# TensorE decides once whether maxima are needed; in masked layers the projection's turns and some of VectorE's work move

## The diff under test

TensorE's program after the first projection is written twice, behind one branch: once with the maxima in it and once without. In masked layers the turns are at steps 2, 6, 9 and 11, not 1, 4, 7 and 10, and the 12 pieces of a projection fill rounds 0 to 2 entirely, so that round 3 has none. VectorE masks what is due at a turn before most of the work there, and its normalising, reducing and root steps move to other steps. GpSimd takes the third (low) part of queries and keys, in every layer, and the kept normalised rows `h0_all`. The decision itself is one comparison on the larger of two bounds.

```diff
-TURNS = {True: (1, 4, 7, 10), False: (1, 5, 9, 13)}
+TURNS = {True: (2, 6, 9, 11), False: (1, 5, 9, 13)}
...
+IN_MASKED_ROUNDS = (("X", 0), ("Q0", 0), ("Q1", 0), ("V", 0), ("X", 1), ("Q0", 1), ("Q1", 1), ("QT", 0), ("KT", 0), ("V", 1),
+                    ("QT", 1), ("KT", 1))
...
-        fills = {(0, 1): ("X", k, 0), (0, 2): ("Q0", k, 0), (0, 3): ("Q1", k, 0), (1, 0): ("V", k, 0), (1, 1): ("X", k, 1),
-                 (1, 2): ("Q0", k, 1), (1, 3): ("Q1", k, 1), (2, 0): ("V", k, 1), (2, 1): ("QT", k, 0), (2, 2): ("KT", k, 0),
-                 (3, 0): ("QT", k, 1), (3, 1): ("KT", k, 1)}
+        if LAYERS[cycle // B][1]:
+            kinds = [(kind, k, a) for kind, a in IN_MASKED_ROUNDS]
+            fills = {divmod(n, 4): what for n, what in enumerate(kinds)}
...
 # TensorE
-                with pe.If(over_limit[0 if causal else 1]):
...
-                        if what and what[0] == "KT" and what[2] == 1:
+                        if large and what and what[0] == "KT" and what[2] == 1:
                             maxima(what[1], (s["exp_done"], u + 1))
...
-            maxima(0)
-            attend(0)
...
+            def rest_of(large):
...
+                if large:
+                    maxima(0)
+                attend(0, large)
+                end_stage(pe, 1)
+                experts(B - 1, large)
+                end_stage(pe, 2)
+                attend(1, large)
+                end_stage(pe, 3)
+                experts(CYCLES - 1)
+
+            with pe.If(over_limit):
+                rest_of(True)
+            with pe.Else():
+                rest_of(False)
...
 # VectorE
-                    dve.wait_ge(s["t_free"], n + 1)
-                    v.tensor_copy(part[MID], rest[:, :]).then_inc(s["split_step"], 1)
-                    dve.wait_ge(s["split_step"], 2 * m + 2)
-                    v.tensor_tensor(part[LO], rest[:, :], part[MID], ALU.subtract).then_inc(s["qs_ready"], 1)
...
+            def split(what):
...
+                v.tensor_copy(QS[k % 2][:, w, MID, a * GW:(a + 1) * GW], rest[:, m % 2, :]).then_inc(s["split_step"], 1)
...
-                        if turns(r, n) is not None:
-                            work_before(cycle, hg, turns(r, n))
-                            work(cycle, hg, turns(r, n))
-                        if n:
+                        if projects and hg in (1, 2) and n == (4 if causal else 9):
+                            root_half(cycle + 1, hg - 1)
+                        if causal and turn == 0:
+                            mask(r, 2)
+                            mask(r, 3)
+                        if turn is not None:
+                            work(cycle, hg, turn)
+                        if n and not (causal and n in (2, 3)):
                             mask(r, n)
-                        if n == 2 and r > first * HGS:
+                        if turn is not None:
+                            work_after(cycle, hg, turn)
+                        if n == divides_1 and r > first * HGS:
                             divide(r - 1, 1)
...
 # GpSimd
+            def copy_rows(k):
+
+                pool.wait_ge(s["rows_ready"], k + 1)
+                for t in range(TB * (k % B), TB * (k % B) + TB):
+                    ins = nc.gpsimd.tensor_scalar(h0_all[:, t, :], x_all[:, t, :], cl["rstd"][:, t, :], cl["nmr"][:, t, :],
+                                                  ALU.mult, ALU.add)
+                ins.then_inc(s["h0_ready"], 1)
+
+            def low(k, a):
+
+                for w in range(2):
+                    m = 4 * k + 2 * a + w
+                    pool.wait_ge(s["split_step"], 2 * m + 2)
+                    of = QS[k % 2][:, w, :, a * GW:(a + 1) * GW]
+                    nc.gpsimd.tensor_tensor(of[:, LO, :], rest[:, m % 2, :], of[:, MID, :], ALU.subtract).then_inc(s["qs_ready"], 1)
```

More of the change, by code:

```diff
@@ L81 @@
 SEMS = ("hn_ready", "t_ready", "t_free", "rows_ready", "squares_ready", "reduced", "v_ready", "log_done", "root_ready",
-        "root_used", "ri_ready", "scaled", "turned", "rope_made", "nq_ready", "qs_ready", "sh_ready", "yT_ready", "small",
+        "root_used", "ri_ready", "scaled", "turned", "rope_made", "nq_ready", "qs_ready", "h0_ready", "sh_ready", "yT_ready", "small",
         "s_ready", "exp_done", "masked", "pv_done", "o_turned", "rc_done", "split_step")
@@ L177, in fills_of @@
         k = cycle + 1
-        fills = {(0, 1): ("X", k, 0), (0, 2): ("Q0", k, 0), (0, 3): ("Q1", k, 0), (1, 0): ("V", k, 0), (1, 1): ("X", k, 1),
-                 (1, 2): ("Q0", k, 1), (1, 3): ("Q1", k, 1), (2, 0): ("V", k, 1), (2, 1): ("QT", k, 0), (2, 2): ("KT", k, 0),
-                 (3, 0): ("QT", k, 1), (3, 1): ("KT", k, 1)}
+        if LAYERS[cycle // B][1]:
+            kinds = [(kind, k, a) for kind, a in IN_MASKED_ROUNDS]
+            fills = {divmod(n, 4): what for n, what in enumerate(kinds)}
+        else:
+            fills = {(0, 1): ("X", k, 0), (0, 2): ("Q0", k, 0), (0, 3): ("Q1", k, 0), (1, 0): ("V", k, 0), (1, 1): ("X", k, 1),
+                     (1, 2): ("Q0", k, 1), (1, 3): ("Q1", k, 1), (2, 0): ("V", k, 1), (2, 1): ("QT", k, 0), (2, 2): ("KT", k, 0),
+                     (3, 0): ("QT", k, 1), (3, 1): ("KT", k, 1)}
     if B <= cycle - 1 < 2 * B:
@@ L247, in build @@
         red8 = sb("red8", [P, P])
-        rest = sb("rest", [P, GW])
+        rest = sb("rest", [P, 2, GW])
         QS = [sb(f"QS{k}", [P, 2, 3, T], BF16) for k in range(2)]
@@ L259, in build @@
         bound = sb("bound", [P, 2])
-        over = sb("over", [P, 2, 2], I32)
+        largest = sb("largest", [P, 1])
+        over = sb("over", [P, 1], I32)
         gain_at = sb("gain_at", [P, D])
@@ L429, in _ @@
         def _(pe):
-            over_limit = []
             t_free = s["t_free"]
@@ L479, in maxima @@
                 causal = LAYERS[k // B][1]
-                with pe.If(over_limit[0 if causal else 1]):
[L481 to L492, removed]
-                            for t in range(TB):
[L494 to L512, removed]
@@ new lines, in maxima @@
+                for signal, value in read:
+                    pe.wait_ge(signal, value)
+                with pe.Fori(0, HGS) as hg:
+                    for h in range(HH):
+                        n = done + HH * hg + h
+                        pe.wait_ge(m["staged"], n + 1)
+                        for w in range(2):
+                            for t in range(TB):
+                                ins = nc.tensor.transpose(PS[0:D, 2 * w + t // G, (t % G) * P:(t % G + 1) * P],
+                                                          head_qk[:, w, t, :], ident[:, :])
+                        ins.then_inc(m["transposed"], 1)
+                        pe.wait_ge(m["copied"], n + 1)
+                        for t in range(TB):
+                            if t >= 1:
+                                pe.wait_ge(m["max"], TB * n + t)
+                            for c in range(CH):
+                                on = causal and t // G == c
+                                ins = nc.tensor.matmul(PS[:, 4 + c, :], head_T[:, t * P:(t + 1) * P],
+                                                       head_T[:, T + c * GW:T + (c + 1) * GW], start=True, stop=not on)
+                                if on:
+                                    ins = nc.tensor.matmul(PS[:, 4 + c, t % G * P:(t % G + 1) * P], ident_bf[:, :],
+                                                           later[:, :], start=False, stop=True)
+                            ins.then_inc(m["scores"], 1)
+                        pe.wait_ge(m["max"], TB * n + TB)
@@ L514, in values @@
+                k_th = done // H + 1
+                pe.wait_ge(m["hi"], 2 * (done + H))
+                turned = PS[0:2 * H, 0:2, :].bitcast(BF16)
+                for t in range(TB):
+                    ins = nc.tensor.transpose(turned[:, 0, t * P:(t + 1) * P],
+                                              SHt[:, t, :, :, :].rearrange("p a b c -> p (a b c)"), ident_bf[:, :])
+                ins.then_inc(m["sh_turned"], 1)
+                pe.wait_ge(m["sh_copied"], k_th)
             def values(r, n):
@@ L546, in scores, with attend @@
                 ins.then_inc(s["s_ready"], 1)
-            def attend(run):
+            def attend(run, large):
                 first, end = plan.run_units[run]
@@ L560, in attend, with experts @@
                             fill(what)
-                        if what and what[0] == "KT" and what[2] == 1:
+                        if large and what and what[0] == "KT" and what[2] == 1:
                             maxima(what[1], (s["exp_done"], u + 1))
-            def experts(k):
+            def experts(k, large=False):
                 s = ffn_sems[k]
@@ L618, in beside @@
                         fill((BESIDE[g, place][:-1], B, int(BESIDE[g, place][-1])))
-                    if k == B - 1 and (g, place) == max(BESIDE):
+                    if large and k == B - 1 and (g, place) == max(BESIDE):
```

(139 more changed lines are left out.)

1 line of the change is left out of this document (removed).

## The program it belongs to

```python
def _L0_attn_ref(x, wq, wk, wv, wproj, g_rms):        # "at"
    q, k, v = projections of x, (B, T, H, 8)
    q, k = rope(rms(q)), rope(rms(k))
    attn = softmax(q @ k.T * scale + 1.0)
    return (attn @ v) @ wproj.T

def _L0_ffn_ref(x, ...):                              # "f0", "f1"
    h = _rms(x, n1_w)
    q, k, v = _rms(heads(wq), qn_w), _rms(heads(wk), kn_w), heads(wv)
    scores = where(causal, q @ k.T * 8 ** -0.5, -inf)
    ao = (softmax(scores) @ v) @ wo.T                 # first 32 columns set to 0
    x = x + ao
    xf = _rms(x, n2_w); the best 2 of 4 experts, weighted   # first 32 columns set to 0
    return x + moe

x = x + 0.5 * _L0_ffn_ref(_layernorm(x), ...)
x = x + _L0_attn_ref(_layernorm(x), ...)
x = x + 0.5 * _L0_ffn_ref(_layernorm(x), ...)
```

## Baseline

| | us |
|---|---|
| time, median of 3 (1664.51 to 1668.15) | 1664.78 |
| the profiled execution's time | 1666.19 |
| its span | 1664.0 |
| PE (TensorE) busy in it | 1470.3 |
| ACT (ScalarE) busy | 1277.4 |
| DVE (VectorE) busy | 864.7 |
| POOL (GpSimd) busy | 181.1 |

### One profiled run, no edit

How to read it: one execution, slowest core, us unless ns; L and a number is a source line. 1 busy time by engine, 2 the same in 40 slices (tenths; PEclk the granted TensorE clock), 3 DMA queues, 4 the chain that set the end, 5 groups by cost and what they waited for, 6 DMA issues and landing times.

```text
span 1664.0 us, 27377 instructions
## 1 busy us (share of the span) xinstructions
PE 1470.3 (88%) x10368; PEld 547.8 (33%) x10368; DVE 864.7 (52%) x2290; ACT 1277.4 (77%) x1590; POOL 181.1 (11%) x269
## 2 busy tenths in 40 slices
PE   3588888798999998999999999989797979899999
PEld 2122212123666561212222222222221222256666
DVE  6676757444556761342252343336766664455453
ACT  0487878796565547999999999998787879765664
POOL 4010202000000220220220210101010110000000
PEclk8698989898999998999999999999998999999999
DMA  4322232310000012131121131131323133000000
GB/s 155 113 72 85 80 89 64 104 45 1 1 0 1 20 60 67 25 99 45 42 82 46 42 95 33 46 101 45 109 56 100 51 106 85 1 7 14 7 14 13
DMA packets 67603, 92.45 MB, mean 56 GB/s; under 512 B 6128, under 2 KB 43248, under 8 KB 67312
## 3 DMA queue, kind: packets, MB, share of 16 engines
q1 hardware_dynamic: 67440, 90.25, 18.7%
HBM read 48.55 MB, written 41.68 MB: 54 GB/s over the span
## 4 chain that ended last, share of the span: by engine, by line
PE 48%; ACT 21%; issue 14%; DVE 13%; DMA 2%; POOL 1%; SPq 0%; ACTq 0%; DVEq 0%; POOLq 0%
ACT probs L730 20%; PE PS L599 15%; PE PS L529 12%; PE PS L544 7%; PE PS L611 6%; PE PS L448 3%; DVE probs L1063 2%; PE PS L453 1%; DVE oT L1027 1%; DVE QS L977 1%; DVE probs L1060 1%; DVE red L915 1%; PE PS L583 1%; DVE QS L975 1%; DMA q_rows<-QS 1%
## 5 line engine op out<-in xcount | busy, mean ns | idle before, releaser
L730 ACT ACTIVATE probs<-PS 128x1024 f32<-128x1024 f32 (+2 forms) x1152 | 1028.6, 1047 | 129.0 <-PE PS L544 124.1
L529 PE MATMUL PS<-probs,V 128*9 128x512 f32 (+3 forms) x5120 | 602.8, 542 | 68.9 <-DVE probs L1063 34.4
L544 PE MATMUL PS<-EQ,EK 64*128 64x512 bf16 (+3 forms) x2560 | 397.7, 360 | 79.7 <-DMA EK<-k_rows 28.7
L544 PEld LDWEIGHTS PS<-EQ,EK 64*128 64x128 bf16 x2560 | 102.0, 94 | 581.0 <-ACT probs L730 453.0
L764 ACT ACTIVATE probs<-PS 128x512 f32<-128x512 f32 x208 | 122.0, 597 | 144.2 <-PE PS L599 143.7
L1060 DVE TENSOR_TENSOR probs<-probs,seen 128x512 f32<-128x512 f32 (+1 forms) x148 | 93.1, 640 | 164.4 <-ACT probs L730 164.4
L1027 DVE STREAM_TRANSPOSE oT<-PS 128x512 f32<-128x512 f32 x96 | 68.7, 715 | 209.3 <-PE PS L529 209.3
L529 PEld LDWEIGHTS PS<-probs,V 128*9 128x9 f32 x5120 | 78.6, 88 | 246.3 <-issue 156.4
L1411 POOL TENSOR_TENSOR turn_a<-nq 128x256 f32<-128x256 f32 x96 | 58.7, 641 | 802.4 <-DVE nq L953 801.8
L599 PE MATMUL PS<-probs,w_ffn 128*128 128x512 f32 x320 | 145.6, 594 | 0.0
L599 PE MATMUL PS<-QS,w_ffn 128*128 128x512 f32 x288 | 139.9, 614 | 0.0
(11 more groups left out here) (124 smaller groups left out, 966.0 us busy)
## 6 DMA issues: line engine op xcount, KB each, us to landing
EQ<-q_rows SPq DMA_DIRECT2D x96, 224.0 KB
EK<-k_rows SPq DMA_DIRECT2D x96, 224.0 KB
q_rows<-QS SPq DMA_DIRECT2D x24, 384.0 KB, 2.9
k_rows<-QS SPq DMA_DIRECT2D x24, 384.0 KB, 2.9
q_rows<-QS SPq DMA_DIRECT2D x24, 256.0 KB, 2.3
k_rows<-QS SPq DMA_DIRECT2D x24, 256.0 KB, 2.5
q_rows<-QS SPq DMA_DIRECT2D x24, 128.0 KB, 1.8
k_rows<-QS SPq DMA_DIRECT2D x24, 128.0 KB, 1.9
```

Source lines behind the costliest of these rows:

```text
L529: ins = nc.tensor.matmul(O_sums[BLOCK * h:BLOCK * h + D + 1, off:GW], V[:, k % 2, i, HH * (r % HGS) + h, :], probs[:, slot, col:col + GW - ...
L544: ins = nc.tensor.matmul(PS[:, unit.bank + j, col:col + w], EK[rows_of, r % 2, pair, i * P:(i + 1) * P], EQ[rows_of, r % 2, pair, c * GW + ...
L730: nc.scalar.activation(probs[:, unit.slot:unit.slot + unit.banks, 0:unit.width], PS[:, unit.bank:unit.bank + unit.banks, 0:unit.width], AC ...
```

## On the chip

Change in run time: -5.1%.

The changed kernel takes 1580.70 us (median of 4 runs, 1580.07 to 1581.64) against 1666.34 us (4 runs, 1664.51 to 1668.15): 0.9487 of the time, 95% interval 0.947 to 0.9503, 85.6 us less. The prediction said 1611 us, 54 us less, with a range from 1591 us: the direction was right, the size was not.

A forecast was written before the change was run, and what follows sets the result against it. TensorE and ScalarE together were taken to bound masked attention, ScalarE the unmasked layer. Six projection cycles at about 8.4 us (50), unmasked layer 2, experts and start 2: 54 us off 1664.8, so 1611 us, 8 in 10 between 1591 and 1640.

The forecast's parts named there:

- What bounds the kernel: Masked attention: TensorE and ScalarE limit together; unmasked layer: ScalarE is the bound.
- the plain one's 16.85 us: Masked round without projection pieces, before the change: 16.85 us, ScalarE busy for 16.75 and TensorE for 15.38.
- its 20.50 us round: Masked round before the change, read as holding four pieces of a projection: 20.50 us, VectorE busy for 16.91.
- Round 3: Last masked round of a projection's cycle: without branch and pieces, 17.3 us for 24.70, 7.4 us less.
- Rounds 0 to 2: Masked rounds taking two more transposes, about 0.7 us each; masks first and VectorE's relief leave 1 us net per cycle.
- What was to eat the gain: Full rounds 0 to 2, VectorE and GpSimd busy: waits for side-bank drains may add 1 us each, 18 us in all.
- The way to end slower: GpSimd slows VectorE, masks come late, 18 full rounds last 24 us: near 1683 us; chance of slower 0.04.
- The small terms: Unmasked layer, bound by ScalarE: 2 us less; branch in the first experts and a shorter start: 2 us more.

## Review

### Why the prediction was wrong

**The main cause.** The change made the kernel 85.6 us faster, and 71.6 us of that lie in 24 masked rounds: the 18 rounds 0 to 2 of the cycles with a projection lost 30.9 us and the six rounds 3 lost 40.7 us. What made them long was TensorE standing still: for masks queued behind VectorE's drains (33.9 us in the two masked layers before, 4.5 after), at the branch over unused code (15.7 us of stops before, none after, and a granted clock of 0.79 to 0.86 in the six rounds 3, then 1.00). Behind the branch's stop further waits were hidden, for key rows of the next cycle that come through memory and for VectorE's turning of the output sums. The change dealt with all of this at once, and moved the steps at which the pieces stand. Undone one at a time in the changed kernel, the order of the masks cost 42.3 us, the branches 39.9 us, the steps of the turns 28.2 us and GpSimd's share 11.0 us; the last two pieces in round 3 again cost 51.9 us. That adds up to twice the gain, so the parts are worth more together than one by one. For the branch this was measured from both sides: it is worth 39.9 us with everything else as changed, and 10.4 us with everything else as before. The other parts were not tried alone in the kernel before.

**What bounds the kernel: right for round 3.** The prediction took masked rounds for limited by TensorE and ScalarE together, and the plain one's 16.85 us as what round 3 would come near. After the change, round 3 of cycle 1 lasts 17.45 us with ScalarE busy for 17.09. The rounds with four pieces last 19.0 us, and in one of them TensorE is busy for 16.66 and ScalarE for 16.42, so they still wait for one another. The prediction also read its 20.50 us round as one with four pieces, and it had three (V at 189.29, QT at 195.97, KT at 201.01 us): by its own figures a piece cost 1.2 us there, not 0.9.

**Round 3: nearly the right size, for half the reason, so in part by luck.** It was to fall from 24.70 to 17.3 us, 7.4 us in each of six cycles, 44 us, because the branch's stop and the low clock behind it go and its pieces move away. Measured, the six rounds lost 40.7 us; five of them last 16.8 to 17.6 us, and the sixth, which keeps two other pieces, 20.4. But with the single decision alone the kernel took 1656.6 us against 1666.97, only 10.4 us less, and these six rounds were 4.0 us longer in its trace: without the stop TensorE reached the next cycle's first scores ahead of its key rows, and waited 17.0 us for them where it had waited 1.4, and 12.8 us more for VectorE's turning of the output sums. The gain needs the pieces to be done a round earlier too, which the prediction counted only as two transposes moved (0.7 us each), and never as an earlier start of the rows' way to memory and back. With everything changed but the branches put back, the kernel took 1620.61 us, so there the branches are worth 39.9 us.

On such a branch the Trainium skill, page "Runtime: NRT & Kernel Launch", section "Instruction fetch mechanics", says that a taken branch whose target is outside the two pages at hand stops execution until the target page is fetched. The traces agree, though they do not show which fetch a stop waited for: TensorE's stops behind the branch were 1.7 to 3.7 us long, and one of the profile's two instruction queues moved 105 packets and 1.72 MB with the branches in place, 84 packets and 1.38 MB with one decision.

**Rounds 0 to 2: the step that failed most.** The prediction gave the new order of masks and the relief of VectorE, less the two transposes moved in, "1 us net" in three rounds of a cycle, 6 us in all; these rounds lost 30.9 us, 5.2 us a cycle. It had read one wait of 1.63 us for a mask as an example, where there were 33.9 us of such waits for that mask in the two masked layers, and it had charged nothing for what follows them: TensorE makes the next scores late, and ScalarE, which had all but the same work to do, waited 106.8 us for scores before and 32.9 us after (in all rounds of the two masked layers, those with the branch's stops too). With the masks behind the work again the waits for masks were 47.5 us (22.3 and 25.2) and the kernel 42.3 us slower. The steps of the turns were left out of the sum altogether, and put back they cost 28.2 us, 18.5 of them in these rounds. The 30.9 us in place of 6 are 25 of the 32 us by which the forecast gain fell short.

**What was to eat the gain: did not.** Full rounds with VectorE and GpSimd side by side might have lost 1 us each. They do slow one another (below), yet with the low parts and the kept rows back on VectorE the kernel was 11.0 us slower, not faster: TensorE then waited 33.5 us for VectorE's turning of the output sums, against 18.5. The way to end slower, full rounds of 24 us, was far off: they last about 19 us.

**The small terms.** The unmasked layer was given 2 us and gained 6.7, and the branch accounts for it: the single decision alone gained the same there. Experts and start together were given 2 us; the start alone gave 3.1.

### What to carry to other kernels

When two engines alternate without slack, a wait's price is not its length: add up all waits of its kind over the stage, and look at what the other engine then waits for. Before counting a stop as a gain, ask what ran during it: here the round trip of the keys through memory and VectorE's row work did, and removing the stop alone brought waits for both in its place. Order the work of a helper engine by who waits for it: what the matmuls need next first, the drains and splits behind it.

### What the runs showed of the hardware

- In the kernel before TensorE stopped for 1.7 to 3.0 us behind eight of the twelve branches that it took; behind two of the unmasked layer's four no stop over 1 us is seen. With the branches put back into the changed kernel, two cycles had two stops each, of 2.67 and 3.69 us in one of them, 4.3 us apart. The granted clock of the round around these two was 0.87, in the rounds 3 before 0.79 to 0.86, and 1.00 in all six rounds 3 of the changed kernel; its levels are 1.2 and 2.4 GHz. It was also 0.86 in the last round of cycle 1 with the single decision alone, which has no stop on "issue" but a wait of 2.17 us for key rows, so the low clock does not need the branch.
- A mask on VectorE that took 0.69 us alone took 1.63 us while GpSimd subtracted beside it (with the masks behind VectorE's work, at least eleven masks in the two masked layers took 1.6 us or more; with GpSimd idle none of 159 took over 0.69 us). The Trainium skill, "GPSIMD Engine Reference", section "Key points", says that GpSimd shares its ways into SBUF with VectorE, and that instructions of VectorE with two inputs from SBUF contend with it; the mask is one, and the trace agrees.
- The subtraction of a low part took 0.76 us on VectorE and 1.21 us on GpSimd (means of 48; medians 0.69 and 1.16), and eight kept rows' tiles in a row 2.13 us on VectorE and 3.6 to 4.1 us on GpSimd. The kernel still gained, as nobody waited on GpSimd for long.
